# The norms behind the mixtures move into the mixtures' own tails, and the last mixture stores its chunks itself

## The chip, the cores and the metric

The kernel runs on one core of a Trainium2 chip. A core has TensorE (matrix products, which it writes to PSUM), VectorE, ScalarE and GpSimd (element by element) and SyncE, which here issues the DMAs. The engines run side by side, each through its own list of instructions in order, and wait for one another on semaphores. In the profile they are PE (with PEld for its weight loads), DVE, ACT, POOL and SP. The metric is the time of one execution on the device in microseconds, the median of several.

## The reference

The model is a chain of eight stages over 2048 tokens of 128 values. Each stage takes the layer norm of the running sum and adds its result to it.

```python
def _layernorm(x, axis=-1, eps=1e-05):
    m = jnp.mean(x, axis=axis, keepdims=True)
    v = jnp.var(x, axis=axis, keepdims=True)
    return (x - m) / jnp.sqrt(v + eps)

x = L0_attn_a_x
x = x + _L0_attn_a_ref(_layernorm(x), ...)   # A: bucket attention, then a dense layer pair with Gelu
x = x + _L0_ffn_ref(_layernorm(x), ...)      # F: two times local attention and gated Gelu layers
x = x + _L0_attn_b_ref(_layernorm(x), ...)   # M: selective scan, then 8 experts, 2 chosen
x = x + _L0_ffn_ref(_layernorm(x), ...)      # F again
x = x + _L1_attn_a_ref(_layernorm(x), ...)   # C: window attention
x = x + _L1_ffn_ref(_layernorm(x), ...)      # H: 16 experts, 4 chosen, and shared ones
x = x + _L1_attn_b_ref(_layernorm(x), ...)   # D: causal attention
x = x + _L1_ffn_ref(_layernorm(x), ...)      # H again
```

The gated layers compute `act(h @ Wg) * (h @ Wu) @ Wd`, times a weight of each token for each expert in M and H. A's layers have no `Wu`. All arithmetic is fp32.

## The kernel before

Everything lies transposed in SBUF: 128 partitions are the features, 2048 columns the tokens. X holds the running sum, H the normed input of a stage, G a second normed tensor. The 2048 columns are worked on in four chunks of 512, a PSUM bank each.

The function `model` walks through the stages "AFMFCHDH". For each it calls `norm` from X to H (the call at L2032), then the stage's function. Each `norm` and each `mixture` is a block of its own, and `nc.all_engine_barrier` stands at the end of each (L205, L411): no engine goes on before all are there. Behind the last stage a block stores X with one DMA of 1 MB (L2053). After stage M one more block issues the load of H's expert weights into the place of M's (L1933).

`norm` works phase by phase, each phase over all four chunks. TensorE multiplies each chunk by a matrix of 1/128 (L160), VectorE subtracts this mean (L192), ScalarE squares (L178), TensorE multiplies the squares by the same matrix (L164), ScalarE takes Ln and Exp with the factor -0.5 (L182, L183), VectorE multiplies (L198). ScalarE loads its table for Ln and Exp at the start (L170).

`mixture` computes all the pairs of dense layers. A unit is one lot of 128 hidden features for one chunk of 512 tokens; `units` lists them by set of weights, then chunk, then lot. Each fp32 product is made of three fast ones, with every operand split in a rounded part ("high", a cast by ScalarE: x_high is the tile e_xh, hid_high is e_hh, w_high is e_wh) and the rest (a subtraction: e_xr by VectorE at L376, e_hr and e_wr by GpSimd at L366 and L358). `three` (L279) issues these three, L280 to L282. For unit n TensorE computes gate(n) and up(n), ScalarE applies Silu or Gelu (L344; L340 where there is no up part, in A), VectorE multiplies by the token's weight (L384, tile spread, only in M and H) and by up (L393 or L395), ScalarE and GpSimd split the product, and TensorE adds the third product down(n) to the chunk's bank of out_ps (e_out). It stands three units behind its gate, so that down(N-3) to down(N-1), N the number of units, follow the last unit. The units: 16 in A, 12 in each of the four F mixtures, 128 in M, 100 in each H.

The sum in out_ps is opened by four products with a matrix of zeros (L294), ahead of the first unit, and closed by four more (L314). Then VectorE adds each chunk of out_ps to the destination (L407, L409). Where `also` is given, it has added that tensor first (L401). The matrix of zeros is made by VectorE at L373. The table of weights spread lands by DMAs issued by SyncE (L273).

Of the kernel before, what the change touches and what calls it, by code (L numbers as in the profile page):

```python
# [23 lines left out]
P = 128  # L24
# [22 lines left out]
    "k": dict(ident=P, mean=P, pairs=P, qcos=LEN, kcos=LEN, qsin=LEN, ksin=LEN,  # L47
# [159 lines left out]

def mixture(net, src, dst, weights, sets, spread=None, experts=0, also=None, func=ACT.Silu, gated=True, gate_bias=None,
            up_bias=None, out_bias=None):
# [8 lines left out]
        "zeroed", "closed", "high_done", "rest_done", "w_high", "w_rest", "gate_ready", "up_ready", "acted",  # L218
        "share_out", "share_even", "share_odd", "weighted", "hidden", "hidden_high", "hidden_rest", "down_done", "added"])
# [6 lines left out]
    first_unit = [groups * lot for lot in first_lot] + [N]  # L226

# [12 lines left out]
    with ExitStack() as ctx:  # L240
# [8 lines left out]
        zeros = net.sbuf("e_zeros", [P, P], F32R, ctx=ctx)  # L249
        gate_ps = net.psum("e_gate", [P, 2, GROUP], ctx)  # L250
        up_ps = net.psum("e_up", [P, 2, GROUP], ctx)
        out_ps = net.psum("e_out", [P, groups, GROUP], ctx)

# [9 lines left out]
        with nc.Block(no_gpsimd_drain=True) as block:  # L263
            if spreads:
                @block.sync
                def _(sp):
                    sp.dma_start(net.share_dram[0:experts, :], spread[0:experts, 1, :]).then_inc(s.share_out, 16)
                    sp.wait_ge(s.share_out, 16)
                    for i, (rows, _, _) in enumerate(spreads):
                        if i >= 2:  # L270
                            sp.wait_ge(s.weighted, spread_units[i - 2])
                        for a, b, expert in rows:
                            sp.dma_start(spread[a:b, i % 2, :],  # L273
                                         net.share_dram[expert:expert + 1, :].to_broadcast([b - a, TOK]))\
                              .then_inc(s.share_odd if i % 2 else s.share_even, 16)

            @block.tensor
            def _(pe):
# [5 lines left out]
                def down(n):  # L284
# [26 lines left out]
                for n in range(max(0, N - 3), N):  # L311
                    down(n)
# [1916 lines left out]
```

## Time and profile before

| | |
|---|---|
| median of 3 runs | 3198.65 us (3196.22 to 3198.87) |
| the profiled execution | 3199.84 us |
| its span in the trace | 3198.1 us |
| mean granted TensorE clock | 0.936 |
| busy: PE, DVE, ACT, POOL | 2735.7, 1961.8, 1610.2, 1107.7 us |

The span is the time between the first and the last instruction of the trace; the execution's own time is a little longer. Busy time is the sum of the instructions' durations on an engine. It tells which engine has the most to do, but not which wait ends last in a stage; for that one needs the timeline of the stage. A duration in brackets there is how long the engine sat idle before the instruction, and what released it.

### The profile page before, as it was taken

The page shows a single profiled execution, that of the slowest core. Times are in us where ns is not written, and L with a number is a line of the kernel's source. Part 1 is how long each engine was busy: PE and PEld are TensorE (multiplying, and loading weights), DVE is VectorE, ACT ScalarE, POOL GpSimd, SP SyncE. Part 2 cuts the span into 40 slices and gives each one's busy share as a digit, 9 for nine tenths or more (in the row PEclk, how much of TensorE's full clock was granted, in tenths as well). Part 3 has the DMA queues.
Part 4 walks back from the last instruction along what each step waited for, and adds up shares of the span by engine and source line. Part 5 has one row for each costly group of instructions (what it writes and reads, how often), then busy time and mean ns, then how long its engine had stood idle before and what let it go on. Part 6 is the DMA issues. An engine that isn't in the chain of part 4 may idle for free. (4 is left out here: it accounts for less than half of the span.)

```text
span 3198.1 us, 51318 instructions
## 1 busy us (share of the span) xinstructions
PE 2735.7 (86%) x18016; PEld 1899.9 (59%) x18016; DVE 1961.8 (61%) x3487; ACT 1610.2 (50%) x3670; POOL 1107.7 (35%) x881
## 2 busy tenths in 40 slices
PE   7988997998577766999898799889599899995998
PEld 4755664665233334888566466568377577774776
DVE  4644554654577775666555465467566477776564
ACT  4456565665434444555565565545355433232554
POOL 1222222322145433777222322235077400000576
PEclk9999998999798888999999899899699999997999
DMA  4000000000000000000100000000144000000442
GB/s 208 2 1 1 1 1 1 1 1 1 0 0 0 0 0 28 31 36 14 63 1 2 0 2 2 1 1 2 37 124 119 14 1 1 1 1 1 120 122 64
DMA packets 9987, 80.56 MB, mean 25 GB/s; under 512 B 1640, under 2 KB 1640, under 8 KB 2280
## 3 DMA queue, kind: packets, MB, share of 16 engines
q1 hardware_dynamic: 9744, 77.39, 7.6%
q8 instruction: 144, 2.36, 0.3%
q14 instruction: 99, 0.81, 0.1%
HBM read 76.01 MB, written 1.38 MB: 24 GB/s over the span
## 5 line engine op out<-in xcount | busy, mean ns | idle before, releaser
L366 POOL TENSOR_TENSOR e_hr<-e_hidden,e_hh 128x512 fp32r<-128x512 f32 x392 | 505.9, 1293 | 274.5 <-ACT e_hh L328 273.9
L1322 POOL TENSOR_TENSOR l_turnedby<-l_turnedby,l_straight 128x512 f32<-128x512 f32 x128 | 200.4, 1566 | 563.9 <-DVE l_turnedby L1369 563.9
L384 DVE TENSOR_TENSOR e_acted<-e_gate,spread 128x512 f32<-128x512 f32 x304 | 210.3, 692 | 189.4 <-ACT e_gate L344 179.6
L832 ACT ACTIVATE t_probs<-t_sc,t_negmax 65x256 f32<-65x256 f32 (+2 forms) x384 | 164.7, 437 | 318.0 <-DVE t_negmax L931 317.0
L344 ACT ACTIVATE e_gate<-e_gate 128x512 f32<-128x512 f32 x304 | 176.9, 582 | 272.0 <-PE e_gate L282 272.0
L393 DVE TENSOR_TENSOR e_hidden<-e_acted,e_up 128x512 f32<-128x512 f32 x328 | 225.6, 688 | 72.7 <-PE e_up L282 35.7
L358 POOL TENSOR_TENSOR e_wr<-w_experts,e_wh 128x384 fp32r<-128x384 f32 (+1 forms) x66 | 80.4, 1218 | 540.1 <-ACT e_wh L322 540.1
L328 ACT ACTIVATE e_hh<-e_hidden 128x512 fp32r<-128x512 f32 x392 | 244.8, 625 | 11.4 <-DVE e_hidden L393 6.8
L1362 DVE TENSOR_TENSOR l_straight<-l_proj,l_cos 128x512 f32<-128x512 f32 x128 | 88.6, 692 | 241.8 <-ACT l_sq L1278 241.8
L1832 POOL TENSOR_TENSOR m_hc<-m_state,m_c 128x1024 f32<-128x1024 f32 x64 | 151.4, 2367 | 242.5 <-DVE m_state L1899 186.7
L1257 ACT ACTIVATE l_size<-l_size 128x512 f32<-128x512 f32 x128 | 81.1, 633 | 263.2 <-DVE l_size L1350 263.2
L280 PE MATMUL e_gate<-e_xh,e_wh 128*128 128x512 f32 x392 | 161.6, 412 | 19.7 <-issue 12.7
L748 PE MATMUL t_op<-t_v,t_turned 128*128 128x64 f32 (+1 forms) x1280 | 151.5, 243 | 16.4 <-DVE t_turned L944 16.4
L280 PE MATMUL e_out<-e_hh,e_wh 128*128 128x512 f32 x392 | 155.0, 395 | 9.9 <-POOL e_hr L366 9.9
L931 DVE TENSOR_REDUCE t_negmax<-t_sc 65x1 f32<-65x256 f32 (+2 forms) x384 | 127.3, 373 | 55.4 <-PE t_sc L707 33.4
L1178 PE MATMUL l_proj<-l_x,w_f 128*128 128x256 f32 x512 | 136.2, 389 | 24.7 <-ACT l_x L1246 24.7
L281 PE MATMUL e_gate<-e_xr,e_wh 128*128 128x512 f32 x392 | 156.5, 399 | 0.0
L282 PE MATMUL e_gate<-e_xh,e_wr 128*128 128x512 f32 x392 | 156.0, 398 | 0.0
L748 PEld LDWEIGHTS t_op<-t_v,t_turned 128*128 128x128 f32 (+1 forms) x1280 | 136.3, 170 | 30.3 <-DVE t_turned L944 30.2
L281 PE MATMUL e_out<-e_hr,e_wh 128*128 128x512 f32 x392 | 152.9, 390 | 0.0
L282 PE MATMUL e_out<-e_hh,e_wr 128*128 128x512 f32 x392 | 152.8, 390 | 0.0
L280 PE MATMUL e_up<-e_xh,e_wh 128*128 128x512 f32 x376 | 148.5, 395 | 0.0
(276 smaller groups left out, 6792.1 us busy)
## 6 DMA issues: line engine op xcount, KB each, us to landing
spread<-share_dram SPq DMA_DIRECT2D x24, 1024.0 KB, 4.7
spread<-share_dram SPq DMA_DIRECT2D x8, 896.0 KB, 5.4
w_experts<-w_e_dram SPq DMA_DIRECT2D x1, 6144.0 KB, 36.5
spread<-share_dram SPq DMA_DIRECT2D x8, 768.0 KB, 5.6
spread<-share_dram SPq DMA_DIRECT2D x8, 640.0 KB, 6.2
w_experts<-w_h_dram SPq DMA_DIRECT2D x1, 4800.0 KB, 14.2
spread<-share_dram SPq DMA_DIRECT2D x8, 512.0 KB, 6.3
w_f<-w_f_dram SPq DMA_DIRECT2D x1, 3213.0 KB, 16.0
```

The lines of the kernel that those rows point to most:

```text
L280: pe.matmul(out, w, x, start=start, stop=False)
L281: pe.matmul(out, w, xr, start=False, stop=False)
L282: return pe.matmul(out, wr, x, start=False, stop=stop)
L328: act.activation(hid_high[:, n % 3, :], hidden[:, n % 2, :], ACT.Copy).then_inc(s.hidden_high, 1)
L344: act.activation(out[:, n % 2, :], gate_ps[:, n % 2, :], func, **bias).then_inc(s.acted, 1)
L366: pool.tensor_tensor(hid_rest[:, n % 3, :], hidden[:, n % 2, :], hid_high[:, n % 3, :].bitcast(F32), ALU.subtract).then_inc(s.hidden_rest, 1)
L384: dve.tensor_tensor(acted[:, n % 2, :], gate_ps[:, n % 2, :], cut(spread[:, i % 2, :], g), ALU.mult).then_inc(s.weighted, 1)
L393: last = dve.tensor_tensor(out, acted[:, n % 2, :], up_ps[:, n % 2, :], ALU.mult)
L748: last = pe.matmul(op[0:rows, g % 2, q * P + j * dim:q * P + (j + 1) * dim], turned[:, h % 3, n * rows:(n + 1) * rows], values[:, hr * dim ...
L832: last = act.activation(probs[0:rows, h % 3, at:at + w], sc[0:rows, h % 2, at:at + w], ACT.Exp, bias=neg_max[0:rows, h, n:n + 1], accum_ou ...
L1322: pool.tensor_tensor(turned_by[:, u % 2, :], turned_by[:, u % 2, :], straight[:, u % 2, :], ALU.add)\
L1832: pool.tensor_tensor(hc[:, b, :, :], state[:, b, :, :], c_sb[:, b, :].unsqueeze(1).to_broadcast([P, C, T]), ALU.mult)\
```

## The change

The class `Tail` is new. A mixture that is given `then` computes the plain norm (no gain, bias or shift in any of the uses here) of its own destination into `then`, chunk by chunk, behind its last products. The mean is not computed by itself: one product with the matrix "centre" (identity minus 1/128) gives the centred chunk, into the bank of out_ps that the chunk's sum has left. The variances go to the banks of gate_ps and up_ps, the squares to the tile `acted`, the roots to `hidden`. The mixtures of A, F (the second of each stage), M and the first H are given `then=H`, and the calls of `norm` behind them are left out; those ahead of the first stage, and behind C and D, stay. The last H is given `store=out`.

The opening and closing zero products are gone: the first down product of each chunk starts the sum and the last one stops it, and VectorE waits for that one product (`last_of[g]`) instead of for all. The adds of `also` move in gated mixtures into the units 4 to 7.

```diff
-    "k": dict(ident=P, mean=P, pairs=P, qcos=LEN, ...
+    "k": dict(ident=P, mean=P, centre=P, pairs=P, qcos=LEN, ...
+class Tail:
+    def centre(self, pe, c):
+        pe.wait_ge(s.t_ready, c + 1)
+        if not self.shift:
+            pe.matmul(out, matrix, x, start=True, stop=True).then_inc(s.t_centred, 1)
+            return
...
+    def variance(self, pe, c):
+        pe.wait_ge(s.t_squared, c + 1)
+        pe.matmul(self.var[c], self.net.w("k", "mean"), self.squared[:, c % 2, :], start=True, stop=True)\
+          .then_inc(s.t_var, 1)
+    def square(self, act, c):
+        act.wait_ge(s.t_centred, c + 1)
+        if c >= 2:
+            act.wait_ge(s.t_var, c - 1)
+        act.activation(self.squared[:, c % 2, :], self.centred[c], ACT.Square).then_inc(s.t_squared, 1)
+    def log(self, act, c):
+        act.wait_ge(s.t_var, c + 1)
+        if c >= 2:
+            act.wait_ge(s.t_scaled, c - 1)
+        act.activation(self.std[:, c % 2, :], self.var[c], ACT.Ln, bias=self.net.w("k", "eps"))\
+           .then_inc(s.t_logged, 1)
+    def exponential(self, act, c):
+        act.wait_ge(s.t_logged, c + 1)
+        act.activation(self.std[:, c % 2, :], self.std[:, c % 2, :], ACT.Exp, scale=-0.5).then_inc(s.t_std, 1)
+    def divide(self, dve, c):
+        dve.wait_ge(s.t_std, c + 1)
+        if self.gain is None:
+            done = dve.tensor_tensor(to, self.centred[c], self.std[:, c % 2, :], ALU.mult)
...
+        done.then_inc(s.t_scaled, 1)
+    def last_of_act(self, act):
+        for c in range(self.chunks + 2):
+            if c >= 2:
+                self.log(act, c - 2)
+            if c < self.chunks:
+                self.square(act, c)
+            if c >= 2:
+                self.exponential(act, c - 2)
+    def last_of_dve(self, dve):
+        for c in range(self.chunks):
+            self.divide(dve, c)
...
 def mixture(...
-            up_bias=None, out_bias=None):
+            up_bias=None, out_bias=None, then=None, store=None):
+    first_of = [min(n for n, unit in enumerate(units) if unit[1] == g) for g in range(groups)]
+    last_of = [max(n for n, unit in enumerate(units) if unit[1] == g) for g in range(groups)]
...
+            tail = Tail(net, s, dst, then, [out_ps[:, c, :] for c in range(groups)],
+                        [t[:, n, :] for t in (gate_ps, up_ps) for n in range(2)], acted, hidden)
... SyncE, behind the loads of spread:
+                if store is not None:
+                    for g in range(groups):
+                        sp.wait_ge(s.t_ready, g + 1)
+                        sp.dma_start(cut(store, g), cut(dst, g)).then_inc(s.stored, 16)
+                    sp.wait_ge(s.stored, 16 * groups)
... TensorE:
-                          hid_high[:, h, :], hid_rest[:, h, :], False, False).then_inc(s.down_done, 1)
-                pe.wait_ge(s.zeroed, 1)
-                for g in range(groups):
-                    pe.wait_ge(s.high_done, g + 1)
-                    pe.matmul(out_ps[:, g, :], zeros[:, :], cut(x_high, g), start=True, stop=False)
+                          hid_high[:, h, :], hid_rest[:, h, :], n == first_of[g], n == last_of[g])\
+                        .then_inc(s.down_done, 1)
-                for n in range(max(0, N - 3), N):
-                    down(n)
-                for g in range(groups):
-                    last = pe.matmul(out_ps[:, g, :], zeros[:, :], cut(x_high, g), start=False, stop=True)
-                last.then_inc(s.closed, 1)
+                down(N - 3)
+                down(N - 2)
+                if tail:
+                    tail.centre(pe, 0)
+                    tail.centre(pe, 1)
+                down(N - 1)
+                if tail:
+                    for c in range(4):
+                        tail.variance(pe, c)
+                        if c < 2:
+                            tail.centre(pe, c + 2)
... ScalarE, behind the loop over the units:
+                if tail:
+                    nc.scalar.preload_act_table_set("natural_log_exp_and_others")
                 if gated:
                     high(N - 1)
+                if tail:
+                    tail.last_of_act(act)
... VectorE:
-                dve.tensor_scalar(zeros[:, :], net.w("k", "ident"), 0.0, None, ALU.mult).then_inc(s.zeroed, 1)
+                for g in range(groups if also is not None and not gated else 0):
+                    residual(g)
                     last.then_inc(s.hidden, 1)
-                if also is not None:
-                    for g in range(groups):
-                        dve.tensor_tensor(cut(dst, g), cut(dst, g), cut(also, g), ALU.add).then_inc(s.added, 1)
-                dve.wait_ge(s.closed, 1)
+                    if also is not None and 4 <= n < 4 + groups:
+                        residual(n - 4)
                 for g in range(groups):
+                    dve.wait_ge(s.down_done, last_of[g] + 1)
                     if also is not None:
                         dve.wait_ge(s.added, g + 1)
...
+                    last.then_inc(s.t_ready, 1)
+                if tail:
+                    tail.last_of_dve(dve)
... model:
-            norm(net, f"{st}{n}", X, H)
+            if n == 0 or stages[n - 1] not in "AFMH":
+                norm(net, f"{st}{n}", X, H)
-        with nc.Block() as block:
-            @block.sync
-            def _(sp):
-                sp.dma_start(out, X[:, :]).then_inc(stored, 16)
-                sp.wait_ge(stored, 16)
```

## Rows read from the trace of the kernel before

**Rows 1.** Windows: us, PE PEld DVE ACT POOL busy (instructions), clock, DMA, GB/s
```profile
248.37:267.58 19.21, 11.65 (x26) 5.27 (x26) 8.25 (x12) 8.63 (x13) 1.19 (x1) 0.91 0.00 0
802.38:823.08 20.70, 12.70 (x26) 5.76 (x26) 11.63 (x16) 8.85 (x14) 1.34 (x1) 0.81 0.00 0
1521.59:1543.06 21.47, 12.95 (x26) 5.77 (x26) 11.37 (x16) 8.88 (x14) 1.30 (x1) 0.82 0.56 229
2081.25:2100.80 19.55, 11.57 (x26) 5.31 (x26) 11.62 (x16) 8.84 (x14) 1.34 (x1) 0.91 0.00 0
2523.22:2540.87 17.65, 9.96 (x26) 4.67 (x26) 7.99 (x12) 8.87 (x14) 1.27 (x1) 1.00 0.00 0
780.00:800.00 20.00, 19.28 (x83) 15.10 (x82) 7.50 (x10) 12.32 (x22) 14.19 (x12) 1.00 0.01 1
```

**Rows 2.** Timeline, F to M: start us, us, engine, line, what [idle before, releaser]
```profile
801.84 3.92 DVE L401 TENSOR_TENSOR X<-X,H 128x512 f32<-128x512 f32 x4
...
801.96 0.63 ACT L328 ACTIVATE e_hh<-e_hidden 128x512 fp32r<-128x512 f32 x1 [0.99 <-DVE e_hidden L395]
...
802.38 0.50 PE L280 MATMUL e_out<-e_hh,e_wh 128*128 128x512 f32 x1 [0.62 <-POOL e_hr L366]
...
804.06 0.50 PE L280 MATMUL e_out<-e_hh,e_wh 128*128 128x512 f32 x1 [0.72 <-POOL e_hr L366]
...
804.63 0.39 PE L282 MATMUL e_out<-e_hh,e_wr 128*128 128x512 f32 x1
...
805.98 2.73 DVE L409 SCALAR_TENSOR_TENSOR X<-e_out,w_f,X 128x512 f32<-128x512 f32 x4 [0.22 <-PE e_out L314]
...
809.58 6.42 PE L160 MATMUL n_mean<-X,w_k 128*128 128x512 f32 x8 [3.64 <-PEq L411]
```

**Rows 3.** Timeline, the norm between H and D, at full clock
```profile
2530.14 3.67 PE L160 MATMUL n_mean<-X,w_k 128*128 128x512 f32 x8 [3.39 <-PEq L411]
...
2533.65 3.60 PE L164 MATMUL n_var<-n_squared,w_k 128*128 128x512 f32 x8
...
2533.85 0.69 DVE L192 TENSOR_TENSOR n_centred<-X,n_mean 128x512 f32<-128x512 f32 x1 [0.17 <-PE n_mean L160]
...
2535.11 0.67 ACT L182 ACTIVATE n_std<-n_var,w_k 128x512 f32<-128x512 f32 x1
...
2536.34 0.67 ACT L182 ACTIVATE n_std<-n_var,w_k 128x512 f32<-128x512 f32 x1
```

**Rows 4.** Lines L344 and L401: ns min/median/max, first and last start
```profile
L344 ACT ACT_TABLE_LOAD  x7: 1283/1283/1283, 504.5 to 2967.6; - x7
...
L401 DVE TENSOR_TENSOR X<-X,H x16: 677/680/1760, 221.6 to 2083.9; 128x512 f32<-128x512 f32 x16
```

**Rows 5.** End of the program: timeline, and the store in the DMA list
```profile
3190.50 2.48 DVE L407 TENSOR_TENSOR X<-X,e_out 128x512 f32<-128x512 f32 x4 [3.99 <-PE e_out L314]
...
3193.81 0.36 SPq L2053 DMA_DIRECT2D out_dram<-X  x1
...
out_dram<-X SPq DMA_DIRECT2D x1, 1024.0 KB, 3.9
```

**Rows 6.** Timeline, start of an F mixture and (last row) of M's
```profile
502.95 2.75 DVE L376 TENSOR_TENSOR e_xr<-G,e_xh 128x512 fp32r<-128x512 f32 x4 [0.83 <-ACT e_xh L332]
...
503.06 2.26 PE L294 MATMUL e_out<-e_xh,e_zeros 128*128 128x512 f32 x4 [6.55 <-ACT e_xh L332]
...
505.13 0.63 PE L280 MATMUL e_gate<-e_xh,e_wh 128*128 128x512 f32 x1
...
506.65 0.69 ACT L344 ACTIVATE e_acted<-e_gate,w_f 128x512 f32<-128x512 f32 x1 [0.86 <-PE e_gate L282]
...
508.04 0.40 PE L281 MATMUL e_gate<-e_xr,e_wh 128*128 128x512 f32 x1
...
1261.70 0.69 DVE L384 TENSOR_TENSOR e_acted<-e_gate,spread 128x512 f32<-128x512 f32 x1 [2.20 <-DMA spread<-share_dram]
```

**Rows 7.** DMA list: KB, us to landing
```profile
w_k<-w_k_dram SPq DMA_DIRECT2D x1, 842.5 KB, 4.4
```

More of the change, by code:

```diff
@@ L46 @@
 COLS = {
-    "k": dict(ident=P, mean=P, pairs=P, qcos=LEN, kcos=LEN, qsin=LEN, ksin=LEN,
+    "k": dict(ident=P, mean=P, centre=P, pairs=P, qcos=LEN, kcos=LEN, qsin=LEN, ksin=LEN,
               heads8=16,
@@ L252, in mixture @@
         out_ps = net.psum("e_out", [P, groups, GROUP], ctx)
+        tail = None
+        if then is not None:
+            tail = Tail(net, s, dst, then, [out_ps[:, c, :] for c in range(groups)],
+                        [t[:, n, :] for t in (gate_ps, up_ps) for n in range(2)], acted, hidden)
         def cut(t, g):
@@ L263, in mixture, with _ @@
         with nc.Block(no_gpsimd_drain=True) as block:
-            if spreads:
-                @block.sync
-                def _(sp):
+            @block.sync
+            def _(sp):
+                if spreads:
                     sp.dma_start(net.share_dram[0:experts, :], spread[0:experts, 1, :]).then_inc(s.share_out, 16)
                     sp.wait_ge(s.share_out, 16)
[L269 to L275, printed above, removed]
+                for i, (rows, _, _) in enumerate(spreads):
+                    if i >= 2:
+                        sp.wait_ge(s.weighted, spread_units[i - 2])
+                    for a, b, expert in rows:
+                        sp.dma_start(spread[a:b, i % 2, :],
+                                     net.share_dram[expert:expert + 1, :].to_broadcast([b - a, TOK]))\
+                          .then_inc(s.share_odd if i % 2 else s.share_even, 16)
+                if store is not None:
[3 more added lines that the diff above has]
+                    sp.wait_ge(s.stored, 16 * groups)
             @block.tensor
@@ L377, in _, with residual @@
                        .then_inc(s.rest_done, 1)
+                def residual(g):
+                    dve.tensor_tensor(cut(dst, g), cut(dst, g), cut(also, g), ALU.add).then_inc(s.added, 1)
+                for g in range(groups if also is not None and not gated else 0):
+                    residual(g)
                 done = 0
@@ L1929, in model @@
         experts_loaded = ctx.enter_context(nc.semaphore("experts_loaded"))
-        stored = ctx.enter_context(nc.semaphore("stored"))
         def load(sp, g, sem):
@@ L1995, in stage_f @@
                 else:
-                    mixture(net, G, X, net.w("f", "w1"), [(1, None)] * LOTS_F, also=H, **more)
+                    mixture(net, G, X, net.w("f", "w1"), [(1, None)] * LOTS_F, also=H, then=H, **more)
         def stage_m(here):
@@ L2011, in stage_c, with stage_h @@
                       net.w("c", "bv"), net.w("c", "bo"))
-        def stage_h(here):
+        def stage_h(here, last):
             spread = net.sbuf("spread", [P, 2, TOK], ctx=here)
@@ L2021, in stage_h @@
             mixture(net, H, X, net.w("h", "w"),
-                    [(1, rows(lot) if lot * P < ROUTED else None) for lot in range(LOTS2)], spread, E2)
+                    [(1, rows(lot) if lot * P < ROUTED else None) for lot in range(LOTS2)], spread, E2,
+                    then=None if last else H, store=out if last else None)
         def stage_d(here):
@@ L2148, in _constants @@
     return masks, dict(
-        ident=ident, mean=np.full((P, P), 1.0 / P, f), pairs=blocks,
+        ident=ident, mean=np.full((P, P), 1.0 / P, f), centre=(ident - f(1.0 / P)).astype(f), pairs=blocks,
         qcos=table(cos * sc * qs), qsin=signed(sin * sc * qs), kcos=table(cos / sc), ksin=signed(sin / sc),
```

49 lines of the change are left out of this document (38 added, 11 removed).

## The prediction, written before the result was known

> **What bounds the kernel now.** I read the table of windows first, then the timeline at the places that the edit touches, and the DMA list for the last store. Inside a mixture TensorE sets the pace: in 20 us in the middle of one it is busy for 19.28 us at full clock, while VectorE is busy for 7.50, ScalarE for 12.32 and GpSimd for 14.19 [rows 1]. At the end of a mixture this stops. The five stretches from the last product but one of a mixture ("T", the start of down(N-2)) to the last multiplication of the norm behind it take 17.65 to 21.47 us, and TensorE has only 26 records in each; its mean granted clock is between 0.81 and 1.00 [rows 1]. They are a string of hand-overs: all adds, a barrier, all means, all squares, all variances, all roots, each over four chunks. The reader should see in the timeline that TensorE waits for GpSimd before down(N-1), that the adds start only after the closing zero products, and that the norm's first product comes 3.6 us after them [rows 2]. All of it is on the path, because the next stage starts behind the barrier. The edit works there, so its value is the length of these stretches and not a share of busy time.
>
> **The change part by part.**
>
> *Norm in the tail, five times* (A to F, F to M, M to F, F to C, H to D). I place the new order on the old durations, in us after T, for F to M. Down(N-2) occupies TensorE to 0.81 (three products; the row of down(N-1) has the same form). A fp32 product over 512 columns is two records; eight records take 3.60, so one product takes 0.86. The eight means end at 2533.81 and VectorE takes up the last at 2533.85: 1.06 after that product's start [rows 3].
> - Adds: VectorE is free at -0.4, no residual add stands there any more, so add 0 and 1 (0.74 each: 2.73 for four at a pitch near 0.66 to 0.74 [rows 2]) are done by 1.1 and add 2 by 1.9.
> - Centre 0 runs 0.81 to 1.67 and centre 1 to 2.53. They are queued ahead of down(N-1), which could have started at 1.68 [rows 2]; it is held until 2.53, 0.85 us, with everything of chunk 3 behind it. It ends at 3.4, add 3 at 4.2.
> - The table load (1.28 [rows 4]) now stands before the last cast e_hh. The cast began at -0.42 [rows 2] and begins now at about -0.1, so e_hr is ready at about 2.0 and not 1.68. The centre products (until 2.53) hide that; without them it would cost 0.3 in each of four mixtures (in A the load follows the cast).
> - TensorE goes on with variance 0 (3.22 to 4.08), centre 2 (to 4.94), variance 1 (5.80), centre 3 (6.66), variance 2 (7.52), variance 3 (8.46, after square 3).
> - ScalarE is the last engine: log 0 at 4.3, square 2 at 5.2 (0.63, as the cast of the same size [rows 2]), exp 0 at 5.7, log 1 at 6.25, square 3 at 6.9, exp 1 at 7.45, then log and exp of chunks 2 and 3 at a pitch of 1.24 [rows 3]: log 2 at 8.0, log 3 at 9.25, exp 3 ends at 10.6. The last division takes 0.69 and ends at 11.3.
>
> So each tail takes 11.3. The five old stretches sum to 19.21 + 20.70 + 21.47 + 19.55 + 17.65 = 98.58; in M to F 0.8 of it is the additional block that issues the load of w_h, which stays. 98.58 - 0.8 - 56.5 = **41.3 us saved**. The barrier behind the norm is replaced by the mixture's own, one for one. Bounds: with every one of some ten hand-overs 0.2 us longer the tail is 13.3 (saving 31); with ScalarE never waiting after centre 0 (1.9, four squares, four pairs, one division) it is 10.1 (saving 47).
>
> *Closing zero products and early adds where no norm is merged.* First F mixture of each F stage, twice. Before, four zero products (0.9) and four adds (2.73) followed the last product; now one add follows it. Down(N-1) started at 804.06 in a mixture of the same form, its last product ended 0.96 later, the adds ended at 805.98 + 2.73 [rows 2]: 3.69. Now 0.07 + 0.74 = 0.81. **2.9 each, 5.8.** Bounds 2.5 and 3.2: the last add can't vanish.
>
> *Last mixture and store.* The adds ran 3190.50 to 3192.98, the store was issued at 3193.81 and landed 3.9 later [rows 5], and the span ends at 3198.1. Now add 3 ends near 3190.3, its store of 256 KB is issued at once (0.36), and then the barrier (0.83, the gap from adds to store) follows. The landing of 256 KB isn't shown: at most the 3.9 of 1 MB; from below, nothing but the issue, 0.4. I take 2.7, nearer to the row of the same kind of transfer: 3190.3 + 2.8 + 0.83 = 3194.0, **4.1 saved** (bounds 2.9 and 6.4). The first three stores run under the work on later chunks.
>
> *Opening zero products, eight times.* TensorE loses four products ahead of gate(0), which starts 505.13 in the row; the parts that it needs are there at about 503.9 (e_xr begins 502.95) [rows 6]. ScalarE's first activation waited 0.86 for it behind the table load. But TensorE is at half clock here (0.63 a record at 505.13), and the first of the short records (0.40) stands at 508.04, 5 us after the first zero product [rows 6]. If the rise moves with the start of the work, 0.8 us later, 1.2 us of head start at half pace less 0.8 us that run at half and not at full pace leave 0.3; if it doesn't move, the head start is worth up to 1.2. I take 0.5 in each of the four F starts, and 0.8 in A, where ScalarE and GpSimd set the pace and not the clock. In M the first multiplication waits for the landing of spread (2.20 us of idle time) [rows 6], and H loads its spread in the same way, so these starts gain nothing. **2.8 in all**, bounds -3 (0.4 lost in each of eight) and +6. The Trainium skill, page TensorE: Matmul & The Clock Gate, section "What's actually happening", states that the throttled state is the default and that activity releases it. By that rule the zero products are of use, and the four F starts give 4 x 0.3 = 1.2 where the head start alone would give 4.8; the row (0.63, later 0.40) bears the rule out, and the time of the rise it can't tell.
>
> *Residual adds in the loop.* In three gated mixtures (F, M, F) four adds each move from the end, where they ran under down(N-1) (3.92 for four, until 805.76, against 805.98 for the first final add [rows 2]), to units 4 to 7. Lowest and longest are 0.68 and 1.76 [rows 4]. The 20 us window holds 83 records, nine a unit, so a unit takes 2.17 [rows 1]. In F VectorE does one multiplication in it and has over 1.4 free, so nothing is lost; in M it does two (1.38) and 0.79 are free. Cost from 0 to 4 x (1.76 - 0.79) = 3.9; I take **0.2**, since four of them together took 3.92 and so only one can have been long. The Trainium skill, page SBUF — State Buffer, section "SBUF: two separate sides", says that VectorE with two SBUF inputs and GpSimd lock each other out of one shared pair of ports for a whole instruction. By it GpSimd could be the loser too; that is the fourth rival.
>
> *Constants.* w_k grows by 128 columns, 64 KB on 842.5 that land in 4.4 [rows 7]: at most 0.33, I take **0.2**.
>
> **Sum**: 41.3 + 5.8 + 4.1 + 2.8 - 0.2 - 0.2 = 53.6. The profiled execution took 3199.84 us (span 3198.1), which gives 3146.2; the median of the runs, 3198.65, is 1.2 lower, so the forecast is **3145.0**.
>
> **Rivals.**
> 1. *TensorE works at half clock in the tail.* For it: after 3.6 us without work the norm's products fell to half pace in the F to M stretch (eight records in 6.42 against 3.67 in H to D [rows 2, 3]). Against it: in the new tail TensorE never waits for more than about 0.1 us before variance 3. At half pace two centres, down(N-1) and six further products end near 15.7 and the division near 18.1: 5 x 6.8 = 34 of the 53.6 are lost, 3179.
> 2. *Starts and hand-overs at their good ends*: starts worth 6 and the store half a us better: 3141. Nothing in the rows forbids it.
> 3. *Longer hand-overs in the tail*, 2 us a boundary (13.3, above): 3155. For it speaks that the chain now changes engine at each chunk; against it that the pitches of the old norm already hold such changes.
> 4. *The residual adds block GpSimd*: 12 adds x 0.68 on the path, where e_hr comes late by as much: 8.2, 3153. Against it: GpSimd is free for 5.8 of 20 us, some 0.6 a unit [rows 1], and e_hr of unit n is used only with gate(n+3).
> 5. *Slower: table loads per unit.* Each mixture has one automatic load (7 at L344 [rows 4]), because cast and Silu or Gelu live with one table. If the load written into the same program makes ScalarE load again before each activation, a unit costs ScalarE 0.69 + 0.63 + 1.28 = 2.60 [rows 2, 4, 6] against the 2.17 of TensorE: 0.43 x 252 gated units = 108, and 16 x 1.28 = 21 in A: 3145 + 129 = 3274. It turns the sign once more than 53.6 / 0.43, about 125, units reload. Against it: the norm has a written load and a Ln, Exp and Square behind it without a second one.
> That the edit doesn't do what it says is excluded but for the last: the norm calls are gone from the stage loop.
>
> **How the numbers follow.** Forecast 0.77 (its own range 3139 to 3152); rival 1 0.05, rival 2 0.08, rival 3 0.05, rival 4 0.02, rival 5 0.03. Rivals 2 to 4 lie within 3137 to 3157, and the bounds of tail and starts carry it that far; what is left outside is rivals 1 and 5 and tails of the rest. Below 0.2% (6.4 us) a difference can't be told from none; faster by more 0.95, within 0.01, slower 0.04 (rival 5 and a rest).
>
> **What would show it.** The stretch from down(N-2) to the last division near 11.3 us in all five places, at granted clock 1.0; variance products of 0.43 us a record; down(N-1) behind centre 1, 0.8 us later than GpSimd's e_hr; ScalarE with log and exp of chunks 2 and 3 back to back as the last work; gate(0) of F about 1.2 us sooner after the barrier, with the rise of the clock near the old delay; M's units 4 to 7 at the pace of the others; 2 or 3 us from the last store's issue to landing; still one table load per mixture from Silu or Gelu plus the written one. Stretches above 14 us, more table loads or longer units would make it wrong.

## The result, and the profile after

The kernel after takes 3147.93 us (median of 4 runs, 3143.97 to 3151.39), the kernel before beside it 3197.49 us. The ratio is 0.9843 [0.9828, 0.9859], so 1.6% faster: 50 us. The forecast of 3145.0 us is 2.9 us below the median and its range holds it. The profiled run took 3151.39 us and is the longest of the four. Their times follow the mean granted clock: 3143.97 us at 0.939, 3147.17 at 0.936, 3148.68 at 0.935, 3151.39 at 0.934.

Head of the page after (busy us, share of the span, instructions):

```profile
span 3149.6 us, 51043 instructions
PE 2711.7 (86%) x17952; PEld 1889.3 (60%) x17952; DVE 1946.7 (62%) x3459; ACT 1607.9 (51%) x3670; POOL 1109.0 (35%) x881
```

TensorE is the busiest engine at 86%. That share averages over stages with different limits, so the reading goes by stretches. These are the same five as in [rows 1], from the start of down(N-2) ("T") to the last division, in the windows table after; each window begins and ends up to 0.1 us outside them:

```profile
249.80:261.10 11.30, 8.63 (x22) 4.00 (x22) 4.54 (x7) 8.32 (x13) 1.27 (x2) 1.00 0.00 0
796.40:807.70 11.30, 8.64 (x22) 4.00 (x22) 5.22 (x8) 7.73 (x13) 1.31 (x2) 1.00 0.00 0
1506.30:1517.50 11.20, 8.63 (x22) 4.00 (x22) 4.84 (x8) 7.65 (x13) 1.27 (x1) 1.00 0.00 1
2053.00:2064.30 11.30, 8.64 (x22) 4.00 (x22) 5.19 (x8) 7.69 (x13) 1.27 (x2) 0.98 0.00 0
2487.50:2498.80 11.30, 8.63 (x22) 4.00 (x22) 4.99 (x8) 7.71 (x13) 1.30 (x2) 1.00 0.00 0
```

The exact lengths are 11.17, 11.18, 11.16, 11.18 and 11.16 us, where [rows 1] has 17.65 to 21.47. TensorE has 22 records instead of 26, and 8.6 of 11.3 us of work. The granted clock is 1.00 in four of them and 0.98 in the one from F to C, where before it was 0.81 to 1.00. The tail from F to M in the timeline after, to be laid beside [rows 2]:

```profile
795.10 1.28 ACT L456 ACT_TABLE_LOAD   x1
...
796.39 0.63 ACT L434 ACTIVATE e_hh<-e_hidden 128x512 fp32r<-128x512 f32 x1
...
796.49 0.50 PE L383 MATMUL e_out<-e_hh,e_wh 128*128 128x512 f32 x1 [0.62 <-POOL e_hr L476]
...
797.10 1.27 POOL L476 TENSOR_TENSOR e_hr<-e_hidden,e_hh 128x512 fp32r<-128x512 f32 x1 [0.67 <-ACT e_hh L434]
797.31 1.88 PE L230 MATMUL e_out<-X,w_k 128*128 128x512 f32 x4
...
798.62 0.79 PE L383 MATMUL e_out<-e_hh,e_wh 128*128 128x512 f32 x1
...
799.25 0.40 PE L384 MATMUL e_out<-e_hr,e_wh 128*128 128x512 f32 x1
...
799.72 1.02 PE L241 MATMUL e_gate<-e_acted,w_k 128*128 128x512 f32 x2
799.92 0.75 DVE L522 SCALAR_TENSOR_TENSOR X<-e_out,w_f,X 128x512 f32<-128x512 f32 x1 [1.66 <-PE e_out L385]
...
800.78 0.69 ACT L256 ACTIVATE e_hidden<-e_gate,w_k 128x512 f32<-128x512 f32 x1 [0.96 <-PE e_gate L241]
...
805.62 0.67 ACT L256 ACTIVATE e_hidden<-e_up,w_k 128x512 f32<-128x512 f32 x1
...
806.32 0.63 ACT L262 ACTIVATE e_hidden<-e_hidden 128x512 f32<-128x512 f32 x1
806.98 0.69 DVE L268 TENSOR_TENSOR H<-e_out,e_hidden 128x512 f32<-128x512 f32 x1 [0.55 <-ACT e_hidden L262]
```

T is 796.49. The two centre products (L230) follow down(N-2) without a gap at T + 0.82. Down(N-1) is queued behind them. Its first record is drawn long (0.79) because it overlaps the one ahead; its second starts at T + 2.76, one pitch of 0.23 behind 2.53. The last e_hr is done at 798.37 (T + 1.88), so the centre products hold down(N-1) 0.65 us longer than e_hr would and the table load is hidden behind them. Add 3 ends at 800.67 (T + 4.18), the first log starts at T + 4.29, the last at T + 9.13, the last exp ends at T + 10.46 and the division at T + 11.18. ScalarE sets the end, as forecast; only the last division follows it.

The start of the first F mixture in the timeline, TensorE alone, beside the same place before in [rows 6]:

```profile
498.19 0.77 PE L383 MATMUL e_gate<-e_xh,e_wh 128*128 128x512 f32 x1 [7.19 <-DVE e_xr L485]
498.75 0.63 PE L384 MATMUL e_gate<-e_xr,e_wh 128*128 128x512 f32 x1
...
503.45 0.62 PE L383 MATMUL e_gate<-e_xh,e_wh 128*128 128x512 f32 x1
503.88 0.43 PE L384 MATMUL e_gate<-e_xr,e_wh 128*128 128x512 f32 x1
504.14 0.40 PE L385 MATMUL e_gate<-e_xh,e_wr 128*128 128x512 f32 x1
```

In the mean of all eight mixtures gate(0) now starts 2.56 us after the barrier instead of 3.52 (in this one 2.41 instead of 3.50). But TensorE's work also starts later (2.56 instead of 1.46, when the zero products began), and here the records stay at half pace (0.63 each) for 5.7 us. Before, 2.9 us after gate(0) they were short. The end of the program in the timeline, and then its store in the DMA list, beside [rows 5]:

```profile
3143.47 3.49 SPq L377 DMA_DIRECT2D out_dram<-X  x4
...
3144.91 0.50 PE L383 MATMUL e_out<-e_hh,e_wh 128*128 128x512 f32 x1 [0.68 <-POOL e_hr L476]
...
3145.91 0.69 DVE L520 TENSOR_TENSOR X<-X,e_out 128x512 f32<-128x512 f32 x1 [0.96 <-PE e_out L385]
```

```profile
out_dram<-X SPq DMA_DIRECT2D x4, 256.0 KB, 2.1
```

The stores of 256 KB land 2.1 us after their issue (median of four). The program ends 3.0 us after the last add; before it was 5.1 (3192.98 to 3198.1). The three lines that the forecast asked about, in the view of lines with minimum, median and maximum in ns, beside [rows 4]:

```profile
L456 ACT ACT_TABLE_LOAD  x5: 1283/1283/1283, 249.7 to 2486.2; - x5
...
L488 DVE TENSOR_TENSOR X<-X,H x16: 679/1014/1531, 223.5 to 2043.5; 128x512 f32<-128x512 f32 x16
...
L450 ACT ACT_TABLE_LOAD  x7: 1283/1283/1283, 498.7 to 2923.4; - x7
```

Five written table loads, and still seven by itself: no load per unit. The residual adds share their time with GpSimd in the loop (median 1.01 us against 0.68).

The difference of the two profiled executions (3199.84 - 3151.39 = 48.4 us), phase by phase. A phase runs from barrier to barrier, and a mixture before has its norm behind it with it. M's row has in both kernels the block behind it in which SyncE issues a load (0.8 us):

| phase | before | after | saved |
|---|---|---|---|
| A's mixture | 50.17 | 41.78 | 8.39 |
| first F mixture, first and second F stage | 37.04, 37.47 | 34.56, 34.23 | 2.48, 3.24 |
| second F mixture, first and second F stage | 50.74, 50.59 | 42.85, 42.39 | 7.89, 8.20 |
| M's mixture, with SyncE's block | 289.43 | 280.00 | 9.43 |
| first H mixture | 241.11 | 234.59 | 6.52 |
| last H mixture | 228.79 | 228.74 | 0.05 |
| behind it, to the end | 4.53 | 0.29 | 4.24 |
| all other phases, not edited | 2208.2 | 2210.2 | -2.0 |

The edited phases give 50.4 us. The others run the same instructions and lost 2.0.

### The profile page after: what moved, and what is told of

It is laid out like the page before. It is cut to its first block and busy times, and to the rows that moved or that the text cites. A ratio compares the mean times of both kernels' runs of the same rounds, so it can differ in the third digit from the quotient of the medians.

```text
span 3149.6 us, 51043 instructions
## 1 busy us (share of the span) xinstructions
PE 2711.7 (86%) x17952; PEld 1889.3 (60%) x17952; DVE 1946.7 (62%) x3459; ACT 1607.9 (51%) x3670; POOL 1109.0 (35%) x881
## 3 DMA queue, kind: packets, MB, share of 16 engines
HBM read 76.07 MB, written 1.38 MB: 25 GB/s over the span
```

## The experiments

Theory: nearly all of the gain is the norm that is done chunk by chunk in the tail at full clock, and the mixtures' starts decide little. Rivals: the gain comes from something else that shortens every stage; the order of TensorE's queue in the tail hardly matters; the missing opening zero products cost what the head start gives. Each run has the kernel before beside it.

**Norms back.** The mixtures run without the tail, the five calls of `norm` are back; all else is as after.

```diff
-                    gate_bias=net.w("a", "b1"), out_bias=net.w("a", "b2"), then=H)
+                    gate_bias=net.w("a", "b1"), out_bias=net.w("a", "b2"))
... the same in F (second mixture), M and the first H
-            if n == 0 or stages[n - 1] not in "AFMH":
-                norm(net, f"{st}{n}", X, H)
+            norm(net, f"{st}{n}", X, H)
```

> The changed kernel with the five norms as calls of their own again; the zero products stay out, the adds early, the last store in chunks. Theory: of the 41.3 us of the five stretches only a part is the merge itself. Without it the last add ends at about 3.45 us after T (down(N-1) at 1.68, its last product 0.96 later, 0.81 for the add) where it ended at 6.3 before, so 2.9 of each stretch stay saved, 14.4 in five, and 26.8 are lost: 3147.9 + 26.8 = 3174.7 (3171 to 3178). Rival: the merge carries all of it, 3147.9 + 41.3 = 3189; a second rival: the freed time is given back in the next stages whatever the tail does, then less than 20 is lost.

Measured: 3175.65 us (3174.06 to 3177.62), ratio 0.9933 [0.9917, 0.9950]. The five stretches from T to the norm's last division in its windows table:

```profile
248.78:263.42 14.64, 9.03 (x22) 3.92 (x22) 7.22 (x11) 8.62 (x13) 1.18 (x1) 1.00 0.00 0
796.03:814.10 18.07, 12.09 (x22) 5.03 (x22) 7.88 (x12) 8.84 (x14) 1.27 (x1) 0.79 0.00 0
1512.06:1530.89 18.83, 12.07 (x22) 5.03 (x22) 7.57 (x12) 8.86 (x14) 1.28 (x1) 0.80 0.64 261
2065.55:2082.03 16.48, 10.49 (x22) 4.56 (x22) 7.87 (x12) 8.83 (x14) 1.28 (x1) 0.90 0.00 0
2504.22:2519.22 15.00, 9.03 (x22) 3.92 (x22) 7.67 (x12) 8.87 (x14) 1.28 (x1) 1.00 0.00 0
```

Without SyncE's 0.8 they sum to 82.2 us against 55.9 with the tails and 97.8 before. So 26.4 us are lost, where 26.8 had been expected, and the tail proper, in place of a norm with its own blocks, is worth a good half of the gain. "Nearly all", as the theory had it, is too much: the other 15.5 us of the stretches are kept here, with the adds that no longer wait for the closing zero products and the residual adds. The 26.4 have two parts. In the two stretches at a granted clock of 1.00 the tail saves 3.5 and 3.8 us. The three others, at 0.79 to 0.90, are together 7.6 us longer than three times the 15.00 of the last; that much is, by estimate, what the tail gains because the clock no longer falls in it.

**Opening zero products kept**, run twice.

```diff
-                          hid_high[:, h, :], hid_rest[:, h, :], n == first_of[g], n == last_of[g])\
+                          hid_high[:, h, :], hid_rest[:, h, :], False, n == last_of[g])\
...
+                pe.wait_ge(s.zeroed, 1)
+                for g in range(groups):
+                    pe.wait_ge(s.high_done, g + 1)
+                    pe.matmul(out_ps[:, g, :], zeros[:, :], cut(x_high, g), start=True, stop=False)
... VectorE, first of all:
+                dve.tensor_scalar(zeros[:, :], net.w("k", "ident"), 0.0, None, ALU.mult).then_inc(s.zeroed, 1)
```

> The changed kernel with the four opening zero products (and the making of the zeros) kept in all eight mixtures. Theory after the result: the opening products cost nothing, because TensorE's clock rises about 1 us later without them, by as much as TensorE starts later (first product 1.46 after the barrier before, 2.5 now; first short record 6.8 before, 7.8 now, means of eight). So 3147.9 + 0 to 1.5, and the first short record back at about 6.8. The prediction's own term says 2.8 are lost: 3150.7. Full head start worth something in each: 3154.

Measured: 3143.73 us (3139.72 to 3144.73), ratio 0.9833 [0.9816, 0.9849]. It looked 4 us better than after, although gate(0) comes 0.96 us later. So it was run again.

> The changed kernel with the opening zero products kept, once more and in five rounds beside the two others, since 3143.7 (3139.7 to 3144.7) stood against 3147.9 and 3149.4 for the changed kernel in two series. Theory: the opening products are of use as work that brings the clock up; 3142 to 3146 again, first short record of the units near 6.4 us after the barrier against 8.0 to 8.9, and the 25th product of a mixture 0.3 earlier. Rival: the gap was chance, the time at which the clock rises in stages that none of these kernels touches; then 3146 to 3150.

Measured: 3147.04 us (3144.65 to 3148.08), ratio 0.9837 [0.9823, 0.9850], at granted clocks of 0.940 and 0.941 (0.940 to 0.942 in the first run). The interval is nearly that of after, so the 4 us did not repeat. In the traces the 25th record of a mixture's own products (zero products not counted) stands 11.18 and 11.27 us behind the barrier in the mean of eight, in after and its repeat 11.70 and 11.05. The opening zero products are worth nothing that these runs resolve. They delay gate(0) by 0.96 us, and the first record at full pace (under 0.45 us) stands 6.4 and 6.7 us behind the barrier in the mean of eight, against 7.8 and 7.5 in after and its repeat.

**One store at the end.** The last H mixture stores nothing; one store of 1 MB stands in a block of its own, as before.

```diff
-                    then=None if last else H, store=out if last else None)
+                    then=None if last else H)
...
+        with nc.Block() as block:
+            @block.sync
+            def _(sp):
+                sp.dma_start(out, X[:, :]).then_inc(stored, 16)
+                sp.wait_ge(stored, 16)
```

> The changed kernel with one store of 1 MB in a block of its own at the end. Theory: the chunked store is worth the 4.2 that the two last phases show: 3152.1, and the end of the span as before, adds, 0.83, issue, 3.9. Rival: the early stores only move the wait, and less than 2 is lost.

Measured: 3146.98 us (3144.16 to 3150.50), ratio 0.9839 [0.9822, 0.9855]; not the expected 3152. The expectation had given the whole 4.2 us of the program's end to the store. The end of that run in the timeline, and its store in the DMA list, show what is the store's:

```profile
3141.88 0.50 PE L383 MATMUL e_out<-e_hh,e_wh 128*128 128x512 f32 x1 [0.69 <-POOL e_hr L476]
...
3142.89 0.69 DVE L520 TENSOR_TENSOR X<-X,e_out 128x512 f32<-128x512 f32 x1 [0.98 <-PE e_out L385]
...
3144.45 0.36 SPq L2171 DMA_DIRECT2D out_dram<-X  x1
```

```profile
out_dram<-X SPq DMA_DIRECT2D x1, 1024.0 KB, 3.9
```

In the timeline before, down(N-1) of this mixture is:

```profile
3188.59 0.50 PE L280 MATMUL e_out<-e_hh,e_wh 128*128 128x512 f32 x1 [0.67 <-POOL e_hr L366]
```

From down(N-1) to the end of the last add it is 1.70 us here and 1.69 after, against 4.39 before (3188.59 to 3192.98): the 2.7 us of the early adds are kept. From the last add (ends 3143.58) to the end of the span (3148.7) it is 5.1 us, as before, against 3.0 after. The store is worth 2.1 us, and the median of this run can't show so little.

**Down(N-1) first.** It stands ahead of the two centre products in TensorE's queue.

```diff
                 down(N - 3)
                 down(N - 2)
+                down(N - 1)
                 if tail:
                     tail.centre(pe, 0)
                     tail.centre(pe, 1)
-                down(N - 1)
```

> The changed kernel with down(N-1) ahead of both centre products. Theory: TensorE's eight fp32 products of 0.86 with the three of down(N-1) are the longest chain of the tail (T + 0.81 to T + 8.4), so the 1.1 us that TensorE would wait for GpSimd before down(N-1) come on top: centre 0 at T + 2.6, variance 3 at about 8.7 to 9.6, last division ends at T + 12.0, 0.8 later in each of five tails: 3147.9 + 4.2 = 3152. Rival: what counts is that chunk 3 is held back 0.25 to 0.85 us by the centres; then the stretches shorten to about 10.6 and the time to 3145.

Measured: 3152.42 us (3147.75 to 3157.05), ratio 0.9864 [0.9847, 0.9880], with 3152 expected. The F to M tail in its timeline:

```profile
794.62 0.50 PE L383 MATMUL e_out<-e_hh,e_wh 128*128 128x512 f32 x1 [0.62 <-POOL e_hr L476]
...
796.55 0.50 PE L383 MATMUL e_out<-e_hh,e_wh 128*128 128x512 f32 x1 [0.98 <-POOL e_hr L476]
...
797.36 1.88 PE L230 MATMUL e_out<-X,w_k 128*128 128x512 f32 x4
...
806.42 0.69 DVE L268 TENSOR_TENSOR H<-e_out,e_hidden 128x512 f32<-128x512 f32 x1 [0.55 <-ACT e_hidden L262]
```

Down(N-1) starts at T + 1.93 instead of 2.53, so 0.6 us sooner, but TensorE stands idle for 0.98 us ahead of it, and centre 0 comes 1.9 us later (T + 2.74). The tail takes 12.49 us instead of 11.18 (four of five are 12.49 or 12.50, A's 11.80). The two intervals of the whole time overlap, the tails don't. The order of the queue is worth 1.3 us in each of four tails: the chain that ends last hangs on the first chunks, not on the last one.

**Residual adds behind the loop**, in the gated mixtures, where they stood before.

```diff
-                    if also is not None and 4 <= n < 4 + groups:
-                        residual(n - 4)
+                for g in range(groups if also is not None and gated else 0):
+                    residual(g)
```

> The changed kernel with the four residual adds of the gated mixtures behind the loop over the units again, one after the other, ahead of the final adds. Theory: in units 4 to 7 they cost nothing or 0.2, at the end they hold the first final adds back (four took 3.9 beside GpSimd's work, from T - 0.5 to T + 3.4, so add 0 ends at T + 4.1 and centre 0, with down(N-1) behind it, starts there and not at 0.8): the tails of F, M and F grow by about 3.3 each, the total by 9 to 10, to 3158. Rival: only add 3 was ever late and the tails grow by less than 1, total 3148 to 3151; if the adds in the units did cost something, M gets shorter by up to 2.

Measured: 3166.35 us (3161.52 to 3168.02), ratio 0.9892 [0.9876, 0.9907]. Slower than after beyond doubt, by 17 us against its repeat (3149.41), and by more than the 3.3 us a tail that had been expected: the three tails take 16.19, 16.17 and 16.22 us, 5.0 more; the two others stay at 11.15 and 11.16. The F to M tail in its timeline:

```profile
795.17 3.90 DVE L488 TENSOR_TENSOR X<-X,H 128x512 f32<-128x512 f32 x4
...
799.00 2.06 DVE L522 SCALAR_TENSOR_TENSOR X<-e_out,w_f,X 128x512 f32<-128x512 f32 x3
...
799.79 3.02 PE L230 MATMUL e_out<-X,w_k 128*128 128x512 f32 x4 [3.12 <-DVE X L522]
...
801.83 1.42 PE L383 MATMUL e_out<-e_hh,e_wh 128*128 128x512 f32 x1
```

The four adds hold the first sum until 799.7, and centre 0 starts at T + 4.08 instead of 0.82 (3.3 us late, as expected). TensorE waits 3.12 us for it, and its granted clock is 0.5 from 800.6 to 804.0: the four records of the two products with "centre" take 3.02 us where they take 1.88 after, down(N-1) is held behind them and add 3 starts at T + 8.42 instead of 3.43. By variance 1 the pace is full again. So of the 5.0 us 3.3 are the late start, and about 1.7 the clock. That is the mechanism of the first rival of the forecast, shown with its condition: not the order of the new tail, but a gap ahead of it. The three tails explain 15 of the 17 us.

**After again**, for the spread.

> The changed kernel itself once more, for the comparison with the three beside it. Its runs lay between 3144.0 and 3151.4 with a mean granted clock of 0.939 to 0.934, the longer the lower. Theory: this spread is the time at which the clock rises in the stages that the change doesn't touch; so again 3147 to 3149 in the median, and a profile whose mixtures sum to 938 +-2. Rival: the first runs were unlucky, then 3144.

Measured: 3149.41 us (3146.82 to 3151.01), ratio 0.9843 [0.9830, 0.9857]. The ratio repeats to the fourth digit.

**Unread products ahead of a mixture.** Since the starts had lost what the head start promised, TensorE gets nine bf16 products at the start of each mixture, while it waits for the casts. They write to a bank of up_ps that an up product starts anew before anything reads it.

```diff
+                for _ in range(9):
+                    pe.matmul(up_ps[:, 1, 0:256], net.ident16[:, :], net.warm, start=True, stop=True)
                 for n, (e, g, k) in enumerate(units):
```

> The changed kernel with nine bf16 products of 128x128 by 256 columns, whose result nobody reads, at the very start of TensorE's part of each mixture, where TensorE has no operands yet. They take 0.21 each at half clock, 1.9 in all, and end before gate(0) at 2.4 after the barrier. Theory: the rise of the clock follows the start of the work; so the first short record of the units comes about 2 us earlier than in the changed kernel (7.8 after the barrier) and 1 earlier than with the zero products (6.4), gate(0) stays at 2.4, and the time falls below that of the kernel with the zero products (3143.7) to 3140 to 3142. Rival: the zero products gained by something else (the place of gate(0), 1 us later); then no gain, 3147 to 3149.

Measured: 3140.66 us (3139.87 to 3142.56), ratio 0.9816 [0.9802, 0.9829], granted clock of the runs 0.941 to 0.944. TensorE in its timeline, the same place as above:

```profile
495.74 2.08 PE L396 MATMUL e_up<-mask_m_local,ident 128*128 128x256 bf16 x9 [5.04 <-PEq L205]
497.88 0.77 PE L383 MATMUL e_gate<-e_xh,e_wh 128*128 128x512 f32 x1
498.44 0.57 PE L384 MATMUL e_gate<-e_xr,e_wh 128*128 128x512 f32 x1
498.85 0.39 PE L385 MATMUL e_gate<-e_xh,e_wr 128*128 128x512 f32 x1
```

Gate(0) starts as long after the barrier as in after (2.41 us), and the short records begin 1.0 us after it instead of 5.7. In the mean of eight mixtures the first of them (under 0.45 us) stands 5.15 us behind the barrier, against 7.8 in after and 7.5 in its repeat. The four F mixtures and their tails take 32.52, 42.05, 33.85 and 40.73 us (after: 34.56, 42.85, 34.23, 42.39). From barrier to T the four F mixtures take 117.3 us in all, against 120.4 to 122.2 in the six profiles without zero or unread products. The interval lies just below that of after again (0.9830 to 0.9857) and touches that of after (0.9828 to 0.9859). All mixtures together gain 5.0 us on after's profile and 1.7 on its repeat's; the rest of the 8.8 us between the medians isn't in edited phases, and no trace shows its cause.

**More of them**, also behind the variances of the norms and at the start of the norms that have other work ahead (shift or root mean square).

```diff
+                if net.warm is not None and (shift or root_mean_square):
+                    for _ in range(6):
+                        pe.matmul(var_ps[:, 3, 0:256], net.ident16[:, :], net.warm, start=True, stop=True)
... behind the variances:
+                if net.warm is not None:
+                    for _ in range(20):
+                        pe.matmul(mean_ps[:, 0, 0:256], net.ident16[:, :], net.warm, start=True, stop=True)
```

> As the one before, and besides 20 such products behind the variances of every norm call but the first, and 6 ahead of the first product in those norms where TensorE waits at the start. Between the last variance of a norm and gate(0) of the next mixture TensorE is without work for 7.2 us in the changed kernel. Theory: with at most some 2 us of it left without work the clock doesn't fall there, the first units run at full clock from gate(0), and each of the six norm-and-mixture pairs gains 1 to 2 us more: 3130 to 3137. Rival: at half clock the 20 products take 4.3 us and end after the norm's last multiplication, so the norms get longer by up to 0.6 each and nothing is gained: 3140 to 3146.

Measured: 3141.24 us (3138.24 to 3145.40), ratio 0.9818 [0.9805, 0.9831]: no gain on the run before it. The starts of the first and of the third F mixture in its timeline, TensorE alone:

```profile
492.62 1.58 PE L402 MATMUL e_up<-mask_m_local,ident 128*128 128x256 bf16 x9 [2.86 <-PEq L211]
494.77 0.77 PE L389 MATMUL e_gate<-e_xh,e_wh 128*128 128x512 f32 x1 [0.56 <-DVE e_xr L493]
...
1745.85 2.08 PE L402 MATMUL e_up<-mask_m_local,ident 128*128 128x256 bf16 x9 [2.85 <-PEq L211]
1747.98 0.77 PE L389 MATMUL e_gate<-e_xh,e_wh 128*128 128x512 f32 x1
```

In both 2.86 us without work are left ahead of the nine. In the first the records are at half pace until 5.25 us after gate(0)'s start, in the third only for 1.4 us. The second F mixture goes like the first, the fourth like the third. In the run before it, where the idle time ahead of the nine is 5.04 us in all four, two of them are early and two late as well. So the unread products bring the rise sooner in some mixtures and not in others, at the same instructions; what decides between them stays open, and more of this work doesn't settle it.

**Unread products ahead of the local attentions too**, and 16 behind the last variance of each tail, on top of the nine.

```diff
+                    for _ in range(16):
+                        pe.matmul(gate_ps[:, 0, 0:256], net.ident16[:, :], net.warm, start=True, stop=True)
... local attention, first on TensorE:
+                for _ in range(9):
+                    pe.matmul(proj_ps[:, 1, :], net.ident16[:, :], net.warm, start=True, stop=True)
```

> The kernel with nine unread products at the start of each mixture (3140.7), with nine more at the start of each of the four local attention stages and 16 behind variance 3 in each of the five tails. Theory: every stretch without TensorE work that is shortened before a stage brings its clock up earlier; local attention starts with 5.8 us of idle time on TensorE before its first product, so its first units gain, 1 us in each of four: 3136 to 3139. Rival: local attention's start waits for ScalarE and VectorE and not for TensorE; then nothing is gained, 3140 to 3142, like the additional products in the norms.

Measured: 3133.66 us (3131.41 to 3139.68), ratio 0.9798 [0.9785, 0.9812]; granted clock 0.943 to 0.949. The interval lies below those of after (0.9828 to 0.9859, and again 0.9830 to 0.9857); with that of the nine alone (0.9802 to 0.9829) it overlaps. It is the fastest kernel of this case: 65.7 us below before and 14 to 16 below the two medians of after. In the profiles the mixtures take 930.3 us (after 938.3, its repeat 935.0), the local attentions 870.4 (873.3, 877.3; before 872.6), of which the first and the last gain 1.0 and 2.0 us on after and two gain nothing. The eleven other profiles spread as much there (first 216.9 to 219.8, last 217.0 to 220.1, here 216.0 and 217.7), so a gain in the local attentions isn't shown.

## Why the prediction was right, and where it was off

**The tails** (41.3 us of 53.6) were right step by step. Forecast and measured after T: centre 0 at 0.81 and 0.82; end of the centre products 2.53 and 2.53 (by the second record of down(N-1)); end of add 3 4.2 and 4.18; first log 4.3 and 4.29; third log 8.0 and 7.88; last log 9.25 and 9.13; last exp's end 10.6 and 10.46; division 11.3 and 11.16 to 11.18. The five stretches were 98.6 us and are 55.9, and SyncE's block of 0.8 us, which was within M's, now follows its stretch: 41.9 us saved. The old durations could be placed in the new order because each of these steps was in the trace at full clock [rows 3], and because TensorE is never without work for long. Norms back gives the tail proper 26.4 of it, 7.6 of these by estimate for the clock that stays up.

**Residual adds** were rightly priced low in the loop. M's mixture takes 267.3 us from the barrier to T before and 267.4 after, so no visible cost is in its units 4 to 7; with the adds behind the loop it takes 267.1, and the profiles of this case spread by as much. What the forecast missed is that this step is what makes the tails possible: it counted the adds as moved from cover to cover, and behind the loop they would cost 15 us.

**Closing zero products**: forecast 2.9 each, and in the first F mixture the end moves from 3.69 to 0.79 us behind the last product (528.97 to 529.76). The whole phases save 2.5 and 3.2.

**Last mixture and store**: forecast 4.1, measured 4.8 by the rows (2.7 for the adds, 2.1 for the store); the phases give 4.3, since this mixture's start lost 0.5. The landing of 256 KB was taken at 2.7 and is 2.1.

**Opening zero products**: this is the step that was off, in its size. The forecast let the rise of the clock move with the start of the work, 0.8 us later, and took 2.8 us of gain, 0.5 in each F start and 0.8 in A's. From the barrier to T the eight mixtures sum to 862.9 us before, 864.8 in after's profile and 861.5 in its repeat: 1.9 lost or 1.4 gained. A's start gains 0.4 in both, the four F starts lose 1.7 or gain nothing. Gate(0) comes 0.96 us sooner. But TensorE's work starts 1.1 us later behind the barrier (1.46 to 2.56), and the first short record 1.0 us later in after's profile (mean of eight, 6.8 to 7.8) and 0.7 in its repeat. The mechanism was right, and by its own sum it gave 0.3 an F start; the 0.5 taken lay above that, and the measured head start and delay (0.96 at half pace less 1.0 or 0.7 at half instead of full pace) leave, by estimate, 0 to 0.1. The kernel with the zero products kept, twice run, agrees with zero to the resolution of the runs. The Trainium skill, page TensorE: Matmul & The Clock Gate, section "What's actually happening", says that the slow clock is the default and that activity lifts it. The trace agrees: with unread work 0.27 us behind the barrier the short records come at 5.15 us instead of 7.5 to 7.8, though not in every mixture.

**The rest**: the larger w_k was priced at 0.2, and the first norm ends at 22.0 us in both kernels. Unedited phases lost 2.0 us in the profiled pair. In ten other profiles the same phases take 2201 to 2214 us with no edit that would explain it (only the last kernels put products in some of them), so this is chance of the run. The profiled pair differs by 48.4 us instead of 53.6: the starts and the adds in the loop, forecast at 2.6 and measured at -1.9, make up about 4.5 of these 5.2, the unedited phases 2.0, and tails, last mixture and store came out 1.3 better. In the repeat's profile the starts are 3.3 us better, so the 2.9 us by which the median was missed are no more than what one profile differs from the next.

**Rivals.** No table load per unit (13 loads in all eight mixtures: one by itself in each, and the five written); no longer hand-overs; GpSimd isn't held up: beside the adds of the gated mixtures its e_hr takes 1.29 to 1.38 us, in the median of all 1.29, and it is VectorE's add that grows. Half clock in the tail isn't there, but it is what happens once the first sum comes 3.3 us late.

## What to carry to other kernels

Work of one stage that needs only a chunk of the stage ahead belongs in that stage's tail, in the order that the chain that ends last asks for: here the first chunks' products go ahead of the last chunk's, although that makes the last one late. Take everything else out of the tail's queues first (four adds of 0.68 us cost 5 us there, since they also let TensorE's clock fall). Where a change cuts idle work ahead of a stage, look at when the clock rises, not only at when the first useful product starts; filling such a gap with unread products was worth more here than taking products away, though it didn't work in every mixture.

## What was unexpected about the hardware

- After 3.12 us without a product TensorE's granted clock fell to the lower level (1.2 of 2.4 GHz) 0.8 us into the centre products, and their four records took 3.02 us instead of 1.88.
- Unread bf16 products ahead of stages, which add work, made the kernel 7 to 16 us faster than after (3140.66 and 3133.66 against 3147.93 and 3149.41), with the whole run's granted clock at 0.942 and 0.948 instead of 0.936. Only 1.7 and 4.7 us of that lie in the mixtures, measured on the repeat's profile (5.0 and 8.0 on after's); which part of the rest is caused by the edit and which is chance stays open.
- The same instructions start at a different clock from one place to the next: with 2.86 us of idle time ahead of nine unread products in each of the four F mixtures, full pace came 5.25 us after gate(0) in one and 1.4 us after it in another.
- The runs of one kernel on one chip differ by 3 to 9 us, and the longer ones have the lower granted clock. A median can't tell steps of 2 us (the store), rows of the same place can.
- A residual add of 0.68 us takes up to 1.53 us beside GpSimd's e_hr, yet in the loop nobody waits for it.
